# A vector engine's scale chain shortened from seven operations to six, and one gate placed between the halves of a minimum

## The chip, the cores and the metric

The kernel runs on one core of a Trainium2 chip. The metric is the device time of one execution in microseconds (us), the median of several runs. Five engines work side by side, each through its own list of instructions in order: TensorE (PE in the profile, with its weight loads as PEld), VectorE (DVE), ScalarE (ACT), GpSimd (POOL) and SyncE (SP), which here issues most of the transfers. They are held together by semaphores that the kernel writes out by hand.

## The reference, cut to what matters

One decoder step with 512 tokens of width 512 goes through self attention, strided cross attention, an MLP, a second attention, a grouped-query attention, and at last a mixture of experts: 8 experts, 2 chosen for each token, hidden width 1792. Only that last part is touched. Its weights are used after a 4-bit quantisation of groups of 128 values, and the quantisation is computed in the kernel:

```python
def qgroup(w):
    w2 = w.reshape(-1, GS)
    wmax = jnp.max(w2, -1, keepdims=True)
    wmin = jnp.min(w2, -1, keepdims=True)
    scales = jnp.clip(wmax - wmin, 1e-05, None) / QMAX
    base = jnp.clip(jnp.round(-wmin / scales), 0.0, QMAX)
    wq = (jnp.clip(jnp.round(w2 / scales) + base, 0.0, QMAX) - base) * scales
    return wq.reshape(shp)
...
for e in range(E):
    up = jax.nn.silu(hn @ qgroup(w1[e]).T) * (hn @ qgroup(w3[e]).T)
    moe = moe + rw[:, e:e + 1] * (up @ qgroup(w2[e]).T)
```

## The kernel before, in words

The experts' weights come in 112 tiles (14 slices of the hidden width, 8 experts each) of 128 partitions by 12 groups of 128 values, that is 1536 values a partition, through a ring of 8 tiles. The tokens are sorted by expert into 15 slots of 128 rows, and the slots are worked off in pairs: 8 pairs for each of the 14 slices, 112 in all, of which every eighth is a single slot (15 is odd). The loop runs over ticks (`phase_experts`, L1350). A tick takes one tile a step on through each engine and one pair of slots through the matmuls. Eight ticks, one slice of the hidden width, are called a lap here.

The tile's way in the ring:

- SP loads a tile. Six ticks ahead of its use, DVE takes its maximum (`extreme`, an instruction of L1153 over 12 groups) in the first half of the tick and its minimum in the second half. On every even tick DVE also computes the scales of the two tiles whose extremes are complete, 24 groups in one go: `scales_part`, parts 0 to 6 (L1536, L1540, L1542, L1544, L1546, L1548, L1550), each waiting on a semaphore for the part before, and spread over the tick between larger instructions. The last, L1550, releases ACT.
- ACT scales 11 of the 12 groups (L851); DVE does the twelfth itself (`own_scale` L1558 and `own_clip` L1566) and rounds the other 11 in one instruction (L857). POOL dequantises the tile (L863).
- PE turns the tile (`turn_unit`, L1819) through PSUM, and ACT copies it into the weights (`w13_unit` L1687, `w2_unit` L1694).

The pair's way: PE multiplies (`hidden`, L1832, 16 instructions for two slots, 8 for one); ACT takes the silu (`silu_pair`, L1700); DVE multiplies it with the other half (`gate`, L1577) and signals `gate_done`; in the next tick PE turns the result (`turn_up`, L1840, which waits for the gate), ACT copies it (`up_pair`, L1706, tile `a`), PE multiplies with the third matrix (`output`, L1851, which waits for that copy), and one tick later DVE adds the sum to the slots' rows (`add_pair`, L1588, waiting for `y_ready`).

DVE's order in a tick is written out in `first_half` (L1605) and `second_half` (L1616): add_pair; part 0; maximum of the tile six ahead; part 1; rounding; part 2 | own_scale; part 3; minimum and gate; part 4; own_clip; parts 5 and 6. Where the gate stands in the minimum is said by `GATE_AT` (L1332): with 6, the minimum is split into two instructions of 6 groups with the gate between them; with 0, the gate comes first and the minimum is one instruction of 12 groups. Seven pairs of a lap have 6 and the single slot has 0. The single slot's tick is an even one, so it has scale parts too. PE's order in a tick is at L1886: turn 8 blocks, turn_up, hidden, turn 4 blocks, output.

In the second half the few lines that matter are these:

```python
at = GATE_AT[pair % PAIRS]
if at > 0:
    extreme(tick + STATS, LO, ALU.min, slice(0, at))
gate(pair)
if at < BLK:
    extreme(tick + STATS, LO, ALU.min, slice(at, BLK))
part_of_scales(tick, 4)
```

Of the kernel before, what the change touches and what calls it, by code (L numbers as in the profile page):

```python
# [17 lines left out]
ALU = mybir.AluOpType  # L18
# [29 lines left out]
ROUND = 1.5 * 2.0 ** 23  # L48
ROUND_UP = 2.0 ** 23
# [1279 lines left out]


HIDDEN_AT, OUTPUT_AT = 5, 6
GATE_AT = (6, 6, 6, 6, 6, 6, 6, 0)  # L1332
ROWS_AT, SHARES_AT = 5, 2
NUMBER_FROM, ROWS_KNOWN_AT = 2 * TILES, 5 * TILES
OWN = 1
SCALE_PARTS = 7
STATS, SCALE_LAG, ROUND_LAG = 6, 3, 2


def pair_at(first, tick):  # L1340

    return tick - first if 0 <= tick - first < PAIRS * FT else None
# [7 lines left out]
def phase_experts(nc, g, dram, out):  # L1350
# [5 lines left out]
    with ExitStack() as ctx:  # L1356
# [66 lines left out]
        def live(u):  # L1423
            return 0 <= u < N
# [41 lines left out]
        def _(dve):  # L1466
# [63 lines left out]
            def scales_part(pair, part):  # L1530

                s = scales[pair % 4]
                hi, lo, scale, inv, base, shift = (s[:, i, :] for i in (HI, LO, SCALE, INV, BASE, SHIFT))
                if part == 0:
                    dve.wait_ge(extremes_done, 2 * pair + 2)
                    dve.tensor_tensor(scale, hi, lo, ALU.subtract).then_inc(scale_step, 1)  # L1536
                    return
                dve.wait_ge(scale_step, (SCALE_PARTS - 1) * pair + part)
                if part == 1:
                    dve.tensor_scalar(scale, scale, 1e-5, 1.0 / 15.0, ALU.max, ALU.mult).then_inc(scale_step, 1)  # L1540
                elif part == 2:
                    dve.reciprocal(inv, scale).then_inc(scale_step, 1)  # L1542
                elif part == 3:
                    dve.scalar_tensor_tensor(base, lo, -1.0, inv, ALU.mult, ALU.mult).then_inc(scale_step, 1)  # L1544
                elif part == 4:
                    dve.tensor_scalar(base, base, ROUND, ROUND, ALU.add, ALU.subtract).then_inc(scale_step, 1)  # L1546
                elif part == 5:
                    dve.tensor_scalar(base, base, 0.0, 15.0, ALU.max, ALU.min).then_inc(scale_step, 1)  # L1548
                else:
                    dve.tensor_scalar(shift, base, ROUND_UP, -1.0, ALU.add, ALU.mult).then_inc(scales_ready, 1)  # L1550

            def own_scale(u):

                if u % 2 == 0:
                    dve.wait_ge(scales_ready, u // 2 + 1)
                s = scales_in(u)
                for b in range(BLK - OWN, BLK):
                    ins = dve.tensor_scalar(tile[u % TILES][:, b, :], tile[u % TILES][:, b, :], s[:, INV, b:b + 1], s[:, SHIFT, b:b + 1],  # L1558
                                            ALU.mult, ALU.subtract)
                ins.then_inc(own_scaled, 1)  # L1560

            def own_clip(u):

                dve.wait_ge(own_scaled, u + 1)
                w = tile[u % TILES][:, BLK - OWN:, :]
                dve.tensor_scalar(w, w, ROUND_UP, ROUND_UP + 15.0, ALU.max, ALU.min).then_inc(rounded, 1)  # L1566
# [6 lines left out]
            def gate(pair):  # L1573
                n = len(slots_of(pair))
                dve.wait_ge(silu_done, pair + 1)
                wait(dve, up_turned, pair - 1)
                dve.tensor_tensor(up[pair % 2][:, 0:n, :], silu[pair % 2][:, 0:n, :], psH[pair % 2][:, 0:n, 1, :], ALU.mult)\  # L1577
                   .then_inc(gate_done, 1)
# [17 lines left out]
            def extreme(u, which, op, some=slice(0, BLK)):  # L1596
                if live(u) and u >= EARLY:
                    ring.extreme(dve, u, which, op, some)

            def part_of_scales(tick, part):  # L1600
                ahead = tick + STATS - 1
                if live(ahead) and ahead % 2 == 1:
                    scales_part(ahead // 2, part)
# [12 lines left out]
            def second_half(tick):  # L1616
                if live(tick + SCALE_LAG):
                    own_scale(tick + SCALE_LAG)
                part_of_scales(tick, 3)
                pair = pair_at(HIDDEN_AT, tick)  # L1620
                if pair is None:
                    extreme(tick + STATS, LO, ALU.min)
                else:
# [7 lines that stand above are left out]
                if live(tick + SCALE_LAG):  # L1631
                    own_clip(tick + SCALE_LAG)
                part_of_scales(tick, 5)
                part_of_scales(tick, 6)

            def both(tick):
                first_half(tick)
                second_half(tick)
# [6 lines left out]
            first_half(-2)  # L1645
            project(1)
            second_half(-2)
            project(2)
            first_half(-1)
            project(3)  # L1650
            second_half(-1)
            choose()
            place()
# [362 lines left out]
```

## Time and profile before

| | |
|---|---|
| median of 3 runs | 1490.93 us (1490.72 to 1492.51) |
| the profiled execution, its own time | 1486.68 us |
| its span, first to last instruction | 1484.9 us |
| mean granted TensorE clock | 0.953 |
| busy share of the span | PE 89%, DVE 78%, ACT 70%, PEld 63%, POOL 58% |
| the expert phase's loop in the span | some 722 to 1463 us |

Times of instructions are in us from the span's start. "Idle" of an instruction is what its engine waited just before it, and the arrow says what ended the wait. Two neighbouring DVE instructions overlap a little in the record (the next starts some hundredths before the one ahead ends), so the spacing from start to start is what an instruction takes of the engine, rather than its duration.

### The profile page before, as it was taken

The numbers are of one execution on the slowest core, as the hardware profiler recorded it, in microseconds if no ns is written. First come the engines' busy times: TensorE is split into PE (matmuls) and PEld (weight loads), VectorE is DVE, ScalarE is ACT, GpSimd is POOL, SyncE is SP. The second block draws the span as 40 slices with busy tenths as digits, with TensorE's granted clock in tenths as the row PEclk, the third lists the DMA queues.
The fourth block names the chain that finished last, engine by engine and source line by source line (L and its number), as shares of the span: only waits on it lengthen the run. The fifth ranks groups of instructions, "written<-read, shape, count | busy, mean of one in ns | idle before, by whom it ended". The sixth has DMA issues, their size and how long they took to land.

```text
span 1484.9 us, 26519 instructions
## 1 busy us (share of the span) xinstructions
PE 1320.3 (89%) x7536; PEld 936.7 (63%) x7536; DVE 1160.1 (78%) x2506; ACT 1045.8 (70%) x2621; POOL 864.6 (58%) x1747
## 2 busy tenths in 40 slices
PE   7898688799788878995799999999999999999993
PEld 3565355477445534854577777777777777777772
DVE  2686266788635547868999999999999999999833
ACT  1675365577345524736699999999999999999930
POOL 1355144366222302326778988778888888888852
PEclk9999899899899989996799999999999999999997
DMA  9020441443010000223534534333333333333114
GB/s 332 25 91 2 137 149 47 132 127 128 1 57 16 1 8 0 86 86 108 183 116 119 118 119 127 115 121 128 116 120 129 111 125 128 111 125 128 44 43 149
DMA packets 64982, 148.78 MB, mean 100 GB/s; under 512 B 11280, under 2 KB 34320, under 8 KB 64720
## 3 DMA queue, kind: packets, MB, share of 16 engines
q1 hardware_dynamic: 62752, 141.11, 29.3%
q0 software_dynamic: 2096, 6.04, 1.1%
q8 instruction: 65, 1.06, 0.3%
q14 instruction: 69, 0.57, 0.1%
HBM read 136.11 MB, written 11.02 MB: 99 GB/s over the span
## 4 chain that ended last, share of the span: by engine, by line
DVE 26%; PE 8%; ACT 8%; POOL 7%; issue 6%; DMA 0%; DVEq 0%; SPq 0%; POOLq 0%; ACTq 0%
DVE scales L1153 15%; POOL moe_tile L863 5%; ACT moe_tile L851 5%; PE moe_psH L1832 3%; DVE wT L857 2%; DVE oT_all L1588 2%; PE moe_psY L1851 2%; PE moe_psY L1866 1%; DVE moe_tile L857 1%; ACT moe_weights L1687 1%; POOL wT L863 1%; DVE moe_up L1577 1%; PE moe_psT L1819 1%; POOL sorted_in L1786 1%; ACT wT L851 1%
## 5 line engine op out<-in xcount | busy, mean ns | idle before, releaser
L863 POOL TENSOR_SCALAR moe_tile<-moe_tile,scales 128x128 f32<-128x128 f32 x672 | 304.8, 468 | 68.1 <-DVE moe_tile L857 67.9
L863 POOL TENSOR_SCALAR wT<-wT,scales 128x128 f32<-128x128 f32 x672 | 293.8, 451 | 57.6 <-DVE wT L857 57.2
L851 ACT ACTIVATE moe_tile<-moe_tile,scales 128x128 f32<-128x128 f32 x616 | 252.5, 493 | 24.8 <-DVE scales L1550 24.8
L851 ACT ACTIVATE wT<-wT,scales 128x128 f32<-128x128 f32 x616 | 252.1, 492 | 23.9 <-DVE scales L1550 23.9
L1832 PE MATMUL moe_psH<-moe_weights,wT 128*128 x840 | 216.8, 381 | 0.8 <-issue 0.8
L1832 PE MATMUL moe_psH<-moe_weights,moe_later 128*128 x840 | 215.6, 379 | 0.0
L1851 PE MATMUL moe_psY<-moe_weights,a 128*128 x420 | 201.5, 599 | 10.0 <-ACT a L1706 7.3
L1153 DVE TENSOR_REDUCE scales<-moe_tile 128x6 f32<-128x768 f32 (+1 forms) x164 | 202.4, 1234 | 0.2 <-issue 0.2
L1153 DVE TENSOR_REDUCE scales<-wT 128x12 f32<-128x1536 f32 (+1 forms) x149 | 200.2, 1344 | 0.0
L1832 PEld LDWEIGHTS moe_psH<-moe_weights,moe_later 128*128 128x128 f32 x840 | 159.7, 190 | 21.6
L1832 PEld LDWEIGHTS moe_psH<-moe_weights,wT 128*128 128x128 f32 x840 | 150.9, 190 | 17.7 <-issue 1.7
L1687 ACT ACTIVATE moe_weights<-moe_psT 128x1024 f32<-128x1024 f32 x112 | 113.0, 1009 | 17.9 <-PE moe_psT L1819 17.9
L1851 PEld LDWEIGHTS moe_psY<-moe_weights,a 128*128 128x128 f32 x420 | 71.4, 190 | 63.7 <-issue 63.3
L450 POOL TENSOR_SCALAR sa_shifted<-sa_shifted,sa_row_inv 128x512 f32<-128x512 f32 x64 | 47.3, 758 | 78.7 <-DVE sa_row_inv L442 78.7
L450 POOL TENSOR_SCALAR attn_shifted<-attn_shifted,attn_row_inv 128x128 f32<-128x128 f32 (+3 forms) x64 | 32.8, 532 | 91.7 <-DVE attn_row_inv L442 91.7
L1819 PEld LDWEIGHTS moe_psT<-ident,wT 128*128 128x128 f32 x448 | 55.0, 147 | 43.9 <-issue 28.8
L1819 PE MATMUL moe_psT<-ident,wT 128*128 128x128 f32 x448 | 61.7, 284 | 15.3 <-POOL wT L863 14.3
L1819 PEld LDWEIGHTS moe_psT<-ident,moe_tile 128*128 128x128 f32 x448 | 53.0, 143 | 32.4 <-issue 27.9
L1588 DVE TENSOR_TENSOR oT_all<-oT_all,moe_psY 128x1024 f32<-128x1024 f32 x52 | 63.0, 1211 | 4.6 <-PE moe_psY L1851 4.4
L1694 ACT ACTIVATE moe_weights<-moe_psV 128x512 f32<-128x512 f32 x112 | 66.2, 591 | 0.2
L450 POOL TENSOR_SCALAR ca_shifted<-ca_shifted,ca_row_inv 128x256 f32<-128x256 f32 x64 | 31.4, 510 | 59.0 <-DVE ca_row_inv L442 59.0
L473 ACT ACTIVATE sa_shifted<-sa_shifted,sa_least 128x512 f32<-128x512 f32 x64 | 45.7, 715 | 27.4 <-DVE sa_least L431 26.9
(405 smaller groups left out, 2764.6 us busy)
## 6 DMA issues: line engine op xcount, KB each, us to landing
wT<-w_moe_dram SPq DMA_DIRECT2D x56, 768.0 KB, 4.4
moe_tile<-w_moe_dram SPq DMA_DIRECT2D x56, 768.0 KB, 4.3
wT<-enc_dram SPq DMA_DIRECT2D x16, 512.0 KB, 7.3
mlp_raw<-w_mlp_dram SPq DMA_DIRECT2D x32, 256.0 KB, 3.5
blocks<-w_attn_dram SPq DMA_DIRECT2D x16, 320.0 KB, 2.9
sorted_in<-causal SPq DMA_DIRECT2D x1, 3840.0 KB, 21.9
wT<-key_mask_dram SPq DMA_DIRECT2D x1, 2048.0 KB, 13.2
w_v<-ca_wkv_dram SPq DMA_DIRECT2D x4, 512.0 KB, 3.6
```

The source lines that it names most:

```text
L450: pool.tensor_scalar(p, p, self.row_inv[:, u:u + 1], 1.0, ALU.mult, ALU.mult).then_inc(self.probs_ready, 1)
L473: act.activation(p, p, ACT.Exp, bias=self.least[:, u:u + 1], scale=-1.0, accum_out=self.row_sum[:, u:u + 1]).then_inc(self.exps_done, 1)
L851: ins = act.activation(out[:, b, :], w[:, b, :], ACT.Relu, bias=s[:, BASE, b:b + 1], scale=s[:, INV, b:b + 1])
L857: return dve.tensor_scalar(w, w, 15.0, ROUND_UP, ALU.min, ALU.add)
L863: ins = pool.tensor_scalar(w[:, b, :], w[:, b, :], s[:, SHIFT, b:b + 1], s[:, SCALE, b:b + 1], ALU.add, ALU.mult)
L1153: ins = dve.tensor_reduce(self.scales_in(u)[:, which, some], self.tile[u % TILES][:, some, :], AXX, op)
L1588: ins = dve.tensor_tensor(mine, mine, psY[:, 0:len(some), :], ALU.add)
L1687: act.activation(weights[:, at:at + W13].rearrange("p (c two n) -> p two c n", c=KC, two=2), psT[:, :, :].rearrange("p two (c n) -> p two ...
L1694: act.activation(weights[:, w2_at(f, e):w2_at(f, e) + D], psV[:, :], ACT.Copy).then_inc(w2_ready, 1)
L1819: ins = pe.transpose(to, tile[u % TILES][:, b, :], g["ident"][:, :])
L1832: ins = pe.matmul(psH[pair % 2][:, n, :, :].rearrange("p a n -> p (a n)"), tokens[c][:, s * P:(s + 1) * P], weights[:, ds(here + c * 2 * P ...
L1851: ins = pe.matmul(psY[:, n, :], upT[:, s, :], weights[:, ds(here + w2_at(f, 0), D)], start=True, stop=True)
```

## The change

The scale chain has six parts in place of seven. Before: the negated minimum times the inverse scale, rounded by adding and subtracting a large number, clipped to 0..15, and then the shift computed from it. After: the minimum, cut to at most 0, times the inverse scale; then one operation that cuts it at -15 and subtracts 2^23, which rounds it and is the shift already; then the base is won back from the shift. Part 4 still stands behind the minimum and part 5, now the last, behind own_clip; nothing stands behind it. And the single slot's gate gets 6 in `GATE_AT`, so that its tick's minimum is split with the gate between the halves.

```diff
-GATE_AT = (6, 6, 6, 6, 6, 6, 6, 0)
+GATE_AT = (6, 6, 6, 6, 6, 6, 6, 6)
...
-SCALE_PARTS = 7
+SCALE_PARTS = 6
...
                 elif part == 3:
-                    dve.scalar_tensor_tensor(base, lo, -1.0, inv, ALU.mult, ALU.mult).then_inc(scale_step, 1)
+                    dve.scalar_tensor_tensor(base, lo, 0.0, inv, ALU.min, ALU.mult).then_inc(scale_step, 1)
                 elif part == 4:
-                    dve.tensor_scalar(base, base, ROUND, ROUND, ALU.add, ALU.subtract).then_inc(scale_step, 1)
-                elif part == 5:
-                    dve.tensor_scalar(base, base, 0.0, 15.0, ALU.max, ALU.min).then_inc(scale_step, 1)
+                    dve.tensor_scalar(shift, base, -15.0, ROUND_UP, ALU.max, ALU.subtract).then_inc(scale_step, 1)
                 else:
-                    dve.tensor_scalar(shift, base, ROUND_UP, -1.0, ALU.add, ALU.mult).then_inc(scales_ready, 1)
+                    dve.tensor_scalar(base, shift, ROUND_UP, -1.0, ALU.add, ALU.mult).then_inc(scales_ready, 1)
...
                 part_of_scales(tick, 5)
-                part_of_scales(tick, 6)
```

## Rows read from the trace of the kernel before

**Rows 1.** The page's first part: busy us, share of the span, instructions.
```profile
PE 1320.3 (89%) x7536; PEld 936.7 (63%) x7536; DVE 1160.1 (78%) x2506; ACT 1045.8 (70%) x2621; POOL 864.6 (58%) x1747
```

**Rows 2.** Busy time by stretch: length, PE, PEld, DVE, ACT, POOL, clock, DMA share, GB/s.
```profile
1062.00:1114.00 52.00, 51.27 (x261) 39.77 (x260) 51.45 (x92) 49.04 (x120) 42.02 (x96) 1.00 0.36 122
...
1370.00:1422.00 52.00, 51.91 (x268) 40.54 (x267) 40.60 (x76) 47.67 (x116) 47.56 (x102) 1.00 0.14 46
```

**Rows 3.** Waits, 760 to 1370 us: who for whom, us, times, longest.
```profile
ACT moe_tile L851 <- DVE scales L1550: 19.9, 24, 1.9
ACT wT L851 <- DVE scales L1550: 18.4, 23, 1.7
PE moe_psY L1851 <- ACT a L1706: 7.3, 18, 0.9
```

**Rows 4.** DVE's waits before the single slot's gate, in order of time (start, us).
```profile
783.71 0.29 DVE L1577 TENSOR_TENSOR moe_up<-moe_silu,moe_psH 128x128 f32<-128x128 f32 x1 [0.39 <-ACT moe_silu L1700]
...
891.63 0.29 DVE L1577 TENSOR_TENSOR moe_up<-moe_silu,moe_psH 128x128 f32<-128x128 f32 x1 [0.40 <-ACT moe_silu L1700]
...
1363.61 0.29 DVE L1577 TENSOR_TENSOR moe_up<-moe_silu,moe_psH 128x128 f32<-128x128 f32 x1 [0.40 <-ACT moe_silu L1700]
```

**Rows 5.** The chain that ended last, after the last minimum: start, us, what.
```profile
1405.20 3.46 PE moe_psH L1832 x16
...
1411.90 1.73 PE moe_psH L1832 x8
...
1416.79 3.46 PE moe_psH L1832 x16
1422.64 3.46 PE moe_psH L1832 x16
```

**Rows 6.** DVE groups by form, 700 to 1484 us: the two last scale parts.
```profile
L1550 DVE TENSOR_SCALAR scales<-scales 128x24 f32<-128x24 f32 x53 | 13.3, 251 | 1.8
...
L1548 DVE TENSOR_SCALAR scales<-scales 128x24 f32<-128x24 f32 x53 | 11.0, 207 | 0.0
```

**Rows 7.** DVE in order of time, single slot's tick (1044.31) and the two after.
```profile
1044.31 1.21 DVE L1588 TENSOR_TENSOR moe_later<-moe_later,moe_psY 128x1024 f32<-128x1024 f32 x1
...
1048.46 0.17 DVE L1544 SCALAR_TENSOR_TENSOR scales<-scales 128x24 f32<-128x24 f32 x1
1049.03 0.29 DVE L1577 TENSOR_TENSOR moe_up<-moe_silu,moe_psH 128x128 f32<-128x128 f32 x1 [0.40 <-ACT moe_silu L1700]
1049.23 1.75 DVE L1153 TENSOR_REDUCE scales<-wT 128x12 f32<-128x1536 f32 x1
1050.89 0.17 DVE L1546 TENSOR_SCALAR scales<-scales 128x24 f32<-128x24 f32 x1
...
1056.17 0.40 DVE L1577 TENSOR_TENSOR moe_up<-wT,moe_psH 128x256 f32<-128x256 f32 x1
...
1062.30 0.42 DVE L1577 TENSOR_TENSOR moe_up<-moe_silu,moe_psH 128x256 f32<-128x256 f32 x1
1062.63 0.95 DVE L1153 TENSOR_REDUCE scales<-moe_tile 128x6 f32<-128x768 f32 x1
1063.50 0.35 DVE L1546 TENSOR_SCALAR scales<-scales 128x24 f32<-128x24 f32 x1
...
1063.89 0.17 DVE L1548 TENSOR_SCALAR scales<-scales 128x24 f32<-128x24 f32 x1
1064.10 0.24 DVE L1550 TENSOR_SCALAR scales<-scales 128x24 f32<-128x24 f32 x1
```

**Rows 8.** PE in order of time around the single slot's tick: its stops and turn_up.
```profile
1042.13 1.88 PE L1851 MATMUL moe_psY<-moe_weights,a 128*128 x4
...
1047.54 1.97 PE L1851 MATMUL moe_psY<-moe_weights,a 128*128 x4 [0.27 <-ACT a L1706]
...
1050.23 0.27 PE L1840 MATMUL moe_psU<-ident,moe_up 128*128 128x128 f32 x1
...
1056.63 0.44 PE L1840 MATMUL moe_psU<-ident,moe_up 128*128 128x128 f32 x2
```

## The prediction

> **What bounds the kernel now.** I read the busy shares first [rows 1]: PE 89%, DVE 78%, neither full over the whole span. The change touches only the expert phase, so the second view is the busy time by stretch [rows 2]. In one lap of that phase, 52 us long, PE is busy for 51.27, DVE for 51.45, ACT for 49.04. After 1370 us, when the last tile has had its minimum, DVE falls to 40.60 and PE rises to 51.91. So two engines stand near full, and the question is which of them sets the lap.
>
> The next two views decide that. The lap's length: the single slot's gate comes at 891.63 and, nine laps later, at 1363.61 [rows 4], so a lap takes (1363.61 - 891.63) / 9 = 52.44 us. PE's own need: in the chain that ended last, behind 1405 us, only PE's matmuls follow one another, and there a tick from hidden product to hidden product takes 6.70 us (1405.20 to 1411.90), the single slot's tick 4.89, the one behind it 5.85 [rows 5]. PE alone would need 6 x 6.70 + 4.89 + 5.85 = 50.94 us. So PE stands 1.50 us a lap, and the timeline shows where: around the single slot, whose tick is short for PE and not for DVE and ACT. Its output waits for the copy of ACT (0.27 shown at 1047.54), and turn_up at 1056.63 starts as the gate of 1056.17 + 0.40 = 1056.57 has ended [rows 7, 8]. DVE in the same lap shows one idle piece, 0.40 us before the single slot's gate [rows 4]. ACT is late because it waits for the last scale part: 19.9 + 18.4 = 38.3 us in 47 times [rows 3]; 18 outputs of PE wait for ACT in turn. DVE is the bound, and it reaches PE both by its gates and through ACT.
>
> The Trainium skill (Perfetto Trace Analysis, Identifying the Most-Contended Engine) says that matmul occupancy is a poor measure of what TensorE has left and that the busy time of weight loads should be read. By it PE would be busy for 39.77 of the 52 us and have 12 us of room; the matmuls' row of the tail gives 1.50. Both say that PE does not set the lap; the trace's room is the one that caps what can be won.
>
> **The change part by part.**
>
> *One operation fewer.* On an even tick the last parts run as L1548 at 1063.89 and L1550 at 1064.10, each bound to the one before [rows 7]. After the change part 4 has own_clip behind it, as now, and the last part follows that; one step of this spacing, 0.21 us, drops out between own_clip and the next add. The mean duration of the removed form is 207 ns [rows 6], the same. Bounds: 0 where DVE then waits for something else, 0.25 if it costs what L1550 does (251 ns [rows 6]). I take 0.21, the spacing and the duration both being of the very instruction. A lap has four even ticks: 0.84. The edited parts 3 and 4 and the last are operations of the same kind on the same 24 values; I cost their new constants at nothing, and if a form were dearer it would show in their mean. ACT gets the scales 0.21 earlier each time. No DMA and no queue of SP or POOL is passed.
>
> The Trainium skill (VectorE: DVE Perf Modes, The TRN2 errata) gives 58 cycles plus the elements over the mode's multiplier at 0.96 GHz, an estimate of (58 + 24) / 0.96 = 85 ns for such an operation at most. The row's 207 ns is more than twice that; by the page's price the four would give 0.34 a lap, by the row 0.84.
>
> *The single slot's gate.* Now: part 3 starts at 1048.46 and ends at 1048.63, DVE stands for 0.40, the gate starts at 1049.03, the whole minimum at 1049.23, part 4 at 1050.89 [rows 7]. Then: the first half of the minimum starts at 1048.63 at the latest and takes 0.87 (1062.63 to 1063.50), the gate starts at 1049.50 and takes 0.20 (1049.03 to 1049.23), the second half 0.87, and part 4 starts at 1050.57: 0.32 earlier. Of the 0.40 of waiting, 0.08 is paid for splitting (2 x 0.87 against 1.66). Bounds: -0.08, if the wait turns up again behind it, to 0.40, if the first half also overlaps the end of part 3. I take 0.32, since silu is there: the gate could start at 1049.03. The gate itself comes 0.47 later. Who waits for it is PE's turn_up at 1050.23, and the gate would end at 1049.50 + 0.29 = 1049.79, still 0.44 ahead. The second half of the minimum repeats two waits that are long met, and the parts that need this minimum come a tick later.
>
> *The sum.* DVE's lap falls by 4 x 0.21 + 0.32 = 1.16, to 51.28, which PE's 50.94 allows. But DVE can't use all of it, as it also waits for PE. The add at 1044.31 stands only 0.30 behind the end of the output it needs (1042.13 + 1.88 = 1044.01) [rows 7, 8]. A loop closes there: from this add over the single slot's tick to the gate of 1056.17, to turn_up, and through PE's unbroken ticks to the next such output. It is 52.44 - 0.30 = 52.14 now and holds one removed operation and the moved gate, so it falls by 0.53 to 51.61, a gain of 0.83. Between 0.83 and 1.16 I take 1.0 us a lap, as the 0.30 is of one lap.
>
> It counts where DVE sets the pace. Ten single-slot stretches from 891.63 to 1363.61 [rows 4] give 10 x 1.0 = 10. The two laps before them take 891.63 - 783.71 = 107.92 us, 3.04 longer than two ordinary ones, so something else holds them in part; for these and the first ticks together I count 2. Behind 1370 PE sets the pace [rows 5], and what PE has won stays. The sum is 12 us: 1486.68 - 12 = 1474.7 for the profiled execution. The median of the runs lies 4.25 above that execution, so the forecast against it is 1490.93 - 12 = 1478.9, taken as 1479.
>
> **The rivals.**
>
> *PE is the bound after all.* For it: PE's 51.27 busy of 52 [rows 2]; if the stops of PE come from ACT's own load (49.04 of 52) and not from DVE, an earlier DVE would only wait more. Against it: ACT's 38.3 us of waiting for DVE [rows 3]. It would leave 0 to 0.4 us a lap over 12 laps, 1486 to 1491.
>
> *The loop through PE gives way wholly.* If ordinary ticks let DVE run ahead and every stop of PE closes, the lap goes to 50.94, 1.50 x 12 = 18 us: 1473. Against it: DVE's own sum stops at 51.28.
>
> *The gate's wait only moves.* If the single slot's gate finds its silu late again, the 0.40 stays and the split's 0.08 is paid: 0.84 - 0.08 = 0.76 a lap over 11 laps' worth, 8 us, 1483. Against it: silu came 0.47 ahead of the new place.
>
> *Slower: the later gate holds PE.* The place is turn_up of the single slot. If the gate ends behind PE's arrival there, PE, then the copy on ACT, then the single slot's output are late. It decides once PE gets there more than 0.44 us earlier relative to DVE than now. PE's 0.27 stop before it may vanish, which leaves 0.17. If this path set the whole lap, the lap would grow by at most the gate's 0.47: 12 x 0.47 = 5.6, to 1496.5. Against it: DVE is itself 0.21 to 0.84 earlier in the lap by then.
>
> **How the numbers follow.** A change under 0.2%, 3 us, can't be told from none in a measurement of this kernel. Forecast (gain 8.5 to 16) 0.68; PE's floor reached 0.06; the wait only moves 0.06; PE bound after all 0.14, of which 0.06 with a gain above 3 us; slower 0.06. So faster is 0.68 + 0.06 + 0.06 + 0.06 = 0.86, the same 0.08, slower 0.06. The range goes from PE's floor, 1473, to 1486, where the bound-by-PE case begins; it leaves out that case's larger part and the slower one, under 0.2.
>
> **What the profile of the changed kernel would show.** The idle piece before the single slot's gate is gone, and that tick has two minima of 6 groups of some 0.94 us. From own_clip one scale part leads to the next add. The gates of the single slot stand 51.3 to 51.6 us apart in place of 52.44. ACT's wait for the last scale part shrinks, and PE's stops at L1851 behind ACT fall below 7.3 us. PE's tail of 6.70 us a tick is as it was. The forecast is wrong if the lap stays above 52.1 with DVE now idle at its gates or adds (PE or ACT is the bound), or if turn_up of the single slot shows a wait for the gate (the slower case).

## The result and the profile after

| | before | after |
|---|---|---|
| median | 1490.72 us (5 runs, 1485.39 to 1492.51) | 1474.52 us (5 runs, 1472.24 to 1477.61) |
| the profiled execution | 1486.68 us | 1472.24 us |
| its span | 1484.9 us | 1470.5 us |

The ratio to the kernel before is 0.9898, 95% interval 0.9877 to 0.9919: some 15 us less. The forecast was 12 us less. Measured again beside other kernels, six runs, the changed kernel gave 0.9922 (0.9903 to 0.9941).

The shares of the whole span again say little. In the page's first part of the changed kernel DVE has 44 instructions and 11 us of work less than in [rows 1]:

```profile
PE 1314.8 (89%) x7536; PEld 936.5 (64%) x7536; DVE 1149.1 (78%) x2462; ACT 1049.6 (71%) x2621; POOL 866.6 (59%) x1747
```

The stretch that stood in [rows 2], now of the changed kernel (length, PE, PEld, DVE, ACT, POOL, clock, DMA share, GB/s):

```profile
1062.00:1114.00 52.00, 51.90 (x268) 40.54 (x267) 51.75 (x90) 50.34 (x123) 43.11 (x98) 1.00 0.37 128
```

PE's matmuls fill 51.90 of 52 us, as they did in the tail before. Of the waits of 760 to 1370 us in [rows 3] these are left, and DVE's is new:

```profile
ACT moe_tile L851 <- DVE scales L1549: 10.5, 21, 1.2
ACT wT L851 <- DVE scales L1549: 10.1, 24, 0.9
...
DVE moe_later L1587 <- PE moe_psY L1849: 1.7, 7, 0.3
...
PE moe_psY L1849 <- ACT a L1704: 0.6, 1, 0.6
```

ACT waits for the last scale part for 20.6 us in place of 38.3, PE's output for ACT's copy for 0.6 in place of 7.3. The new wait is that of DVE's add for PE. The single slot's tick, which [rows 7] showed, now reads so in DVE's timeline:

```profile
1088.12 1.22 DVE L1587 TENSOR_TENSOR moe_later<-moe_later,moe_psY 128x1024 f32<-128x1024 f32 x1 [0.25 <-PE moe_psY L1849]
...
1092.35 0.17 DVE L1545 SCALAR_TENSOR_TENSOR scales<-scales 128x24 f32<-128x24 f32 x1
1092.44 0.94 DVE L1153 TENSOR_REDUCE scales<-wT 128x6 f32<-128x768 f32 x1
1093.30 0.27 DVE L1576 TENSOR_TENSOR moe_up<-moe_silu,moe_psH 128x128 f32<-128x128 f32 x1
1093.50 0.94 DVE L1153 TENSOR_REDUCE scales<-wT 128x6 f32<-128x768 f32 x1
1094.36 0.16 DVE L1547 TENSOR_SCALAR scales<-scales 128x24 f32<-128x24 f32 x1
1094.44 0.21 DVE L1565 TENSOR_SCALAR moe_tile<-moe_tile 128x128 f32<-128x128 f32 x1
1094.57 0.17 DVE L1549 TENSOR_SCALAR scales<-scales 128x24 f32<-128x24 f32 x1
1094.66 1.21 DVE L1587 TENSOR_TENSOR moe_later<-moe_later,moe_psY 128x1024 f32<-128x1024 f32 x1
```

The 0.40 us of idle before the gate is gone. From part 3 to part 4 the tick takes 1094.36 - 1092.35 = 2.01 us, before it took 1050.89 - 1048.46 = 2.43 [rows 7]. The 0.25 before the add at 1088.12 is the new wait. And the chain that ended last, which before ran through DVE, ACT and POOL by turns, shows what sets the lap now (start, us, what):

```profile
1086.37 1.73 PE moe_psY L1849 x4
1088.10 0.02 issue
1088.12 0.04 DVE moe_later L1587
...
1093.30 0.27 DVE moe_up L1576
...
1099.37 0.42 DVE moe_up L1576
1099.78 0.04 issue
1099.83 0.44 PE moe_psU L1838 x2
1100.27 3.49 PE moe_psH L1830 x16
```

From the output of PE to the add, through DVE's single-slot tick and the one behind it to the next pair's gate, from there to turn_up, and then, without a gap, through PE's ticks: the loop that the prediction named is the chain itself.

Where the 14.4 us of the two spans went can be counted from gate to gate of the single slot. The first of them moved from 783.71 to 783.08 (0.63); the change didn't win that, because the first pair's gate had moved by 0.93 already (738.24 to 737.31), and from it to the single slot's the ticks take 45.77 where they took 45.47. The two laps behind it, 107.92 us before, take 887.73 - 783.08 = 104.65 (3.27). The nine laps of 52.44 take 1350.35 - 887.73 = 462.62, where they took 471.98 (9.36). The lap into the tail falls from 51.71 to 50.64 (1.07). Together 14.33, of which 13.7 lie in the laps. The first and the last of these gates in the changed kernel's timeline, without a wait:

```profile
783.08 0.28 DVE L1576 TENSOR_TENSOR moe_up<-moe_silu,moe_psH 128x128 f32<-128x128 f32 x1
...
887.73 0.27 DVE L1576 TENSOR_TENSOR moe_up<-moe_silu,moe_psH 128x128 f32<-128x128 f32 x1
...
1350.35 0.27 DVE L1576 TENSOR_TENSOR moe_up<-moe_silu,moe_psH 128x128 f32<-128x128 f32 x1
```

Behind the first two, the lap is 51.40 us (eight laps from 939.14 to 1350.35), 1.04 less than 52.44.

### The profile page after: what moved, and what is told of

Same layout as the page of the kernel before. It is cut to its first block, busy times and chain, and to the rows that moved or that the text cites. A ratio compares the mean times of both kernels' runs of the same rounds, so it can differ in the third digit from the quotient of the medians.

```text
span 1470.5 us, 26487 instructions
## 1 busy us (share of the span) xinstructions
PE 1314.8 (89%) x7536; PEld 936.5 (64%) x7536; DVE 1149.1 (78%) x2462; ACT 1049.6 (71%) x2621; POOL 866.6 (59%) x1747
## 4 chain that ended last, share of the span: by engine, by line
PE 39%; DVE 12%; issue 3%; POOL 1%; DMA 0%; ACT 0%; SPq 0%; DVEq 0%; POOLq 0%
PE moe_psH L1830 19%; PE moe_psY L1849 10%; DVE scales L1153 6%; PE moe_psT L1817 4%; PE moe_psV L1817 2%; DVE moe_tile L857 2%; PE moe_psY L1864 1%; PE moe_psU L1838 1%; DVE moe_up L1576 1%; POOL moe_tile L863 0%; DVE wT L857 0%; DMA moe_weights<-by_token 0%; DVE x L1664 0%; PE moe_psY L1809 0%; DVE scales L1536 0%
## 5 line engine op out<-in xcount | busy, mean ns | idle before, releaser
L851 ACT ACTIVATE wT<-wT,scales 128x128 f32<-128x128 f32 x616 | 252.1, 492 | 14.5 <-DVE scales L1549 14.4
L1153 DVE TENSOR_REDUCE scales<-wT 128x6 f32<-128x768 f32 (+1 forms) x161 | 202.1, 1255 | 0.0
```

What stands on the lines that cost most here:

```text
L851: ins = act.activation(out[:, b, :], w[:, b, :], ACT.Relu, bias=s[:, BASE, b:b + 1], scale=s[:, INV, b:b + 1])
L1153: ins = dve.tensor_reduce(self.scales_in(u)[:, which, some], self.tile[u % TILES][:, some, :], AXX, op)
```

## The experiments

Runs of one kernel differ by up to some 12 us here, more than most effects, so each lap below is the mean of eight, read from the trace between the single slot's gates from about 940 to 1350 us; the time beside it says whether the whole agrees.

### The six operations alone

```diff
-GATE_AT = (6, 6, 6, 6, 6, 6, 6, 6)
+GATE_AT = (6, 6, 6, 6, 6, 6, 6, 0)
```

(against the changed kernel). Expected:

> The changed kernel with the single slot's gate back ahead of its minimum; the six-part chain stays. My theory: each even tick is 0.27 us shorter than before (7.07 to 6.80, in ticks with two slots), the 0.40 us of idle before the single slot's gate stays. DVE's own lap 52.44 - 4 x 0.27 = 51.36, the loop from the add through the single slot's tick to turn_up and back through PE 52.14 - 0.27 = 51.87, so a lap of 51.4 to 51.9, and a total 7 to 11 us below before (0.5% to 0.75%). Rival (the gate did it, the removed operation is hidden): a lap of 52.2 or more, under 3 us.

Measured: a lap of (1354.58 - 941.16) / 8 = 51.68 us, 0.76 below before; median 1477.75 us, ratio to before 0.9934 (0.9906 to 0.9962). The shorter chain does the larger part alone. One thing was not as expected: the idle before the single slot's gate shows once between 880 and 1345 us and not in every lap. The gate's wait is short by itself now, some 0.09 a lap in place of 0.40. That fits ACT's own rows, where the wait for the last scale part falls from 2.98 to 1.95 us a lap, so that the silu can come sooner; no run parts the two:

```profile
1095.93 0.17 DVE L1545 SCALAR_TENSOR_TENSOR scales<-scales 128x24 f32<-128x24 f32 x1
1096.19 0.29 DVE L1576 TENSOR_TENSOR moe_up<-moe_silu,moe_psH 128x128 f32<-128x128 f32 x1
1096.39 1.75 DVE L1153 TENSOR_REDUCE scales<-wT 128x12 f32<-128x1536 f32 x1
```

From part 3 to the gate it is 0.26 us here and 0.57 in [rows 7].

### The gate alone

```diff
-GATE_AT = (6, 6, 6, 6, 6, 6, 6, 0)
+GATE_AT = (6, 6, 6, 6, 6, 6, 6, 6)
```

(against the kernel before). Expected:

> The kernel before, with seven parts, and only the single slot's gate moved between the halves of its minimum. My theory: the 0.40 us of idle goes and no other wait takes its place; DVE's lap 52.44 - 0.42 = 52.02, even ticks of other pairs stay at 7.07; a total 4 to 6 us below before (0.3% to 0.4%). Rival (the wait only moves): lap within 0.1 of 52.44, the total within 2 us of before.

Measured: a lap of (1360.89 - 945.17) / 8 = 51.97 us, 0.47 below before; median 1482.45 us, ratio 0.9963 (0.9944 to 0.9983). No wait of DVE's gates is left between 880 and 1345 us: the wait didn't move, it went. Apart, the two parts give 0.76 and 0.47, together 1.04 and not their sum of 1.23. Two things overlap there: the shorter chain alone already takes some 0.31 of the 0.40 that the moved gate takes, and in the changed kernel DVE's add waits for PE, 0.25 in the tick shown above.

### Seven operations in another order

The kernel before with the moved gate, and its seven parts kept; only their places differ:

```diff
...
                     gate(pair)
+                    part_of_scales(tick, 4)
                     if at < BLK:
                         extreme(tick + STATS, LO, ALU.min, slice(at, BLK))
-                part_of_scales(tick, 4)
+                part_of_scales(tick, 5)
                 if live(tick + SCALE_LAG):
                     own_clip(tick + SCALE_LAG)
-                part_of_scales(tick, 5)
                 part_of_scales(tick, 6)
```

> The kernel before with the gate moved as in the change, and its seven parts kept, but set so that none stands directly behind the part it waits for: the fifth part behind the gate, the sixth behind the minimum, own_clip, then the seventh. Theory of waiting: what the change removed is mostly the wait of one part for the part right ahead of it, the operation itself costs 0.09 from start to start; even ticks come to 6.89 in place of 6.80 in the changed kernel and 7.07 before, a lap of 51.4 to 51.7, a total within 4 us above the changed kernel. Theory of the count: an operation costs its 0.27 wherever it stands; even ticks stay near 7.07, the lap near 52.0, the total 8 us or more above the changed kernel.

Measured: a lap of (1349.98 - 937.34) / 8 = 51.58 us, ordinary even ticks of mostly 6.87 or 6.92; median 1476.67 us, ratio 0.9930 (0.9909 to 0.9952). So the same number of operations with the same semaphores, placed so that none stands right behind the one it waits for, brings the lap from 51.97 to 51.58, and leaving one out brings it another 0.18 down to 51.40. But the 0.18 is not what the operation cost. From add to add, as means over the same eight laps (us):

| | the four even ticks | the tick ahead of the single slot's | lap |
|---|---|---|---|
| seven, old order, gate moved | 27.57 | 6.12 | 51.97 |
| seven, new order | 27.14 | 6.14 | 51.58 |
| six (the changed kernel) | 26.62 | 6.50 | 51.40 |

On DVE's even ticks the order wins 0.43 and the operation left out 0.52. Of the 0.52 the changed kernel gives 0.36 back in the tick ahead of the single slot's, at whose end the add waits for PE; with seven in the new order DVE has next to no idle time, 0.01 us a lap.

The end of an ordinary even tick in the three kernels. First with the seven in their old order (the gate moved):

```profile
1076.02 0.17 DVE L1546 TENSOR_SCALAR scales<-scales 128x24 f32<-128x24 f32 x1
1076.11 0.41 DVE L1566 TENSOR_SCALAR wT<-wT 128x128 f32<-128x128 f32 x1
1076.43 0.19 DVE L1548 TENSOR_SCALAR scales<-scales 128x24 f32<-128x24 f32 x1
1076.65 0.24 DVE L1550 TENSOR_SCALAR scales<-scales 128x24 f32<-128x24 f32 x1
1076.80 1.21 DVE L1588 TENSOR_TENSOR oT_all<-oT_all,moe_psY 128x1024 f32<-128x1024 f32 x1
```

Then the seven in the new order:

```profile
1079.41 0.18 DVE L1546 TENSOR_SCALAR scales<-scales 128x24 f32<-128x24 f32 x1
1079.51 0.94 DVE L1153 TENSOR_REDUCE scales<-wT 128x6 f32<-128x768 f32 x1
1080.37 0.30 DVE L1548 TENSOR_SCALAR scales<-scales 128x24 f32<-128x24 f32 x1
1080.58 0.21 DVE L1566 TENSOR_SCALAR moe_tile<-moe_tile 128x128 f32<-128x128 f32 x1
1080.72 0.26 DVE L1550 TENSOR_SCALAR scales<-scales 128x24 f32<-128x24 f32 x1
1080.89 1.21 DVE L1588 TENSOR_TENSOR moe_later<-moe_later,moe_psY 128x1024 f32<-128x1024 f32 x1
```

And the changed kernel, with six:

```profile
1119.59 0.17 DVE L1547 TENSOR_SCALAR scales<-scales 128x24 f32<-128x24 f32 x1
1119.67 0.41 DVE L1565 TENSOR_SCALAR wT<-wT 128x128 f32<-128x128 f32 x1
1119.99 0.19 DVE L1549 TENSOR_SCALAR scales<-scales 128x24 f32<-128x24 f32 x1
1120.10 1.21 DVE L1587 TENSOR_TENSOR oT_all<-oT_all,moe_psY 128x1024 f32<-128x1024 f32 x1
```

In the old order L1550 starts 0.22 behind L1548, as L1548 has ended and 0.03 of idle has passed, and the add 0.15 behind L1550; the changed kernel has 0.11 for its last part. In the new order the parts don't get cheaper as a whole: L1546 takes 0.10 there, but L1548 0.21 and L1550 0.17, and over the eight laps all seven parts take 3.93 us a lap where they took 3.90. What the order won is 0.13 of DVE's idle time and 0.30 of `own_clip` (L1566), which waits for no scale part. Its groups between 940 and 1350 us, first in the old order, then in the new:

```profile
L1566 DVE TENSOR_SCALAR wT<-wT 128x128 f32<-128x128 f32 x32 | 8.3, 259 | 0.0
L1566 DVE TENSOR_SCALAR moe_tile<-moe_tile 128x128 f32<-128x128 f32 x32 | 8.1, 253 | 0.0
...
L1566 DVE TENSOR_SCALAR wT<-wT 128x128 f32<-128x128 f32 x32 | 6.9, 216 | 0.0
L1566 DVE TENSOR_SCALAR moe_tile<-moe_tile 128x128 f32<-128x128 f32 x31 | 6.7, 216 | 0.0
```

In the old order 13 of 64 last 0.41 or more in place of 0.21, as at 1076.11 above; in the new order none does. POOL dequantises at that moment:

```profile
1075.99 0.44 POOL L863 TENSOR_SCALAR wT<-wT,scales 128x128 f32<-128x128 f32 x1
```

The `own_clip` of 1076.11 starts some 0.33 ahead of the end of this instruction of POOL and ends 0.08 behind it. In the kernels before, gate alone, seven spaced and changed, 42 of 256 are long in these laps; each starts 0.33 to 0.35 ahead of the end of POOL's instruction and ends 0.08 to 0.10 behind it, and of the other 214, which start elsewhere in it, none lasts more than 0.24. So the expected lap came true, but the theory behind it, that the removed time is a part's wait for the part ahead, is borne out for 0.13 of the 0.39. The rest went with where `own_clip` falls beside POOL; no run moved POOL's work to test it.

### The add behind half of the maximum

The changed kernel; in the single slot's tick the add stands later:

```diff
+                late = pair is not None and pair % PAIRS == PAIRS - 3
-                if pair is not None:
+                if pair is not None and not late:
                     add_pair(pair)
                 part_of_scales(tick, 0)
-                extreme(tick + STATS, HI, ALU.max)
+                if late:
+                    extreme(tick + STATS, HI, ALU.max, slice(0, BLK // 2))
+                    add_pair(pair)
+                    extreme(tick + STATS, HI, ALU.max, slice(BLK // 2, BLK))
+                else:
+                    extreme(tick + STATS, HI, ALU.max)
```

> The changed kernel, where in the single slot's tick the add no longer stands first but between two halves of the maximum, 1.0 us later. My theory: the lap of 51.40 of the changed kernel is set by the loop through PE (the add waits 0.25 us for the output just ahead); with that wait gone DVE's own sum sets it, 50.94 of work plus 0.08 for one more split: a lap of 51.0 to 51.2, 2 to 5 us below the changed kernel. Rival (the lap is set by DVE's or ACT's work and the 0.25 is only where the slack shows): the wait turns up at another add or gate, the lap stays at 51.4 or grows by the split's 0.08.

Measured: a lap of (1351.03 - 942.32) / 8 = 51.09 us, 0.31 below the changed kernel. That shows that the wait for PE held the 51.40, and not DVE's own work: with one more split on DVE (an estimated 0.08) and that wait gone, the lap is shorter. What holds 51.09 isn't told apart: DVE's idle time is 0.08 a lap, PE shows no idle piece, and PE's own need worked out from the tail is 50.94. In the whole it can't be told from the changed kernel (median 1473.83 us, ratio 0.9901, 0.9870 to 0.9931), because the first two laps grow from 52.51 and 52.14 to 53.21 and 52.93. There DVE waits once for a tile's transfer, 0.82 of the 1.5 that the two laps grow; seven spaced and the late gate show such a wait too, 0.5 and 0.3, the other kernels none:

```profile
814.82 1.75 DVE L1153 TENSOR_REDUCE scales<-moe_tile 128x12 f32<-128x1536 f32 x1 [0.82 <-DMA moe_tile<-w_moe_dram]
```

### The gate behind the whole minimum

The slower rival at its place: the single slot's gate later still.

```diff
-GATE_AT = (6, 6, 6, 6, 6, 6, 6, 6)
+GATE_AT = (6, 6, 6, 6, 6, 6, 6, 12)
```

> The changed kernel with the single slot's gate behind the whole minimum: no split, the gate 0.8 us later. The slower rival of the prediction tried at its place: PE's turn_up of the single slot now finds the gate late. My theory: PE stops there by about 0.6 us, but it has 0.3 of stops behind that place anyway, so the lap goes from 51.40 to 51.4 to 51.8. Rival (the single slot's path through PE is slack): no stop at turn_up, the lap at 51.3.

Measured: a lap of (1352.95 - 938.87) / 8 = 51.76 us, 0.36 above the changed kernel; one run, 1474.65 us. PE stops where the prediction said it would:

```profile
1094.39 0.33 PE L1838 MATMUL moe_psU<-ident,moe_up 128*128 128x128 f32 x1 [0.42 <-DVE moe_up L1576]
```

So the mechanism of the slower rival exists; with the gate in the middle it is not reached.

### The row numbers one lap later

POOL issues eight small transfers (row numbers) between the tiles 16 to 23, in the two laps that are longer than the rest. Two kernels, before and changed, with

```diff
-NUMBER_FROM, ROWS_KNOWN_AT = 2 * TILES, 5 * TILES
+NUMBER_FROM, ROWS_KNOWN_AT = 3 * TILES, 5 * TILES
```

> The kernel before, with POOL's eight row-numbering transfers issued with tiles 24 to 31 in place of 16 to 23, that is one lap later. Theory (the long laps at the start are made by these transfers, behind which POOL dequantises just while DVE's last small operations run): the lap of 54.4 us moves on by one; the first lap, 783 to 838 before, comes to 52.4 to 53.0. Rival (the start of the loop makes them long): the laps stay 54.4 and 53.5.

> The changed kernel with the same shift of POOL's eight transfers by one lap. Theory: the first lap comes to 51.4 to 51.8 in place of 52.51, so that between the two shifted kernels the first lap gains 1.0 (as an ordinary lap does) and not 1.9, and the lap onto which the transfers move gains 1.4 to 1.9. Rival: the first lap still gains 1.9 between the two kernels, wherever the transfers are.

Measured, the first four laps: 52.45, 54.43, 53.72, 52.67 us in the kernel before and 51.96, 52.42, 52.87, 51.32 in the changed one (one run each, 1487.88 and 1476.37 us). Where the transfers were not moved the four are 54.41, 53.51, 52.46, 52.72 and 52.51, 52.14, 51.41, 51.40. The long lap moves with the transfers, and so does the large gain: 1.90 in the first lap at their old place, 2.01 in the second at their new one. The lap behind it, in which the last two transfers fall, gains 1.37 at the old place and 0.85 at the new. The rival falls. My number for the first lap failed: it gains 0.49 and not 1.0.

### Both later: the add, and every second tile

The kernel with the later add, and POOL's eight transfers spread over 16 tiles:

```diff
-                if 0 <= n < 2 * TT:
+                if 0 <= n < 4 * TT and n % 2 == 0:
+                    n = n // 2
```

> The changed kernel with the single slot's add between the halves of its maximum, and POOL's eight row-numbering transfers issued on every second tile, 16 to 30, in place of every one. If the transfers are what makes the first two laps long, both come to 51.1 to 52.0 in place of 52.51 and 52.14, the later laps to 51.1 as in the run with the add alone; 3 to 6 us below the changed kernel, 16 to 21 below the one before (1.1% to 1.4%). Rival (POOL's eight transfers cost the same wherever they stand): the first two laps together stay near 104.6, at most 3 us below the changed kernel.

Measured: the first three laps 51.76, 51.97 and 51.60 us, then 51.06; median 1473.42 us, ratio 0.9893 (0.9869 to 0.9917), within the spread of the changed kernel's. To tell them apart both ran side by side:

> The changed kernel as it is, beside the next on the same chip: a ratio to the kernel before within 0.988 to 0.992 and, in the trace, laps of 51.4 after the first two. Nothing is told apart by this run alone; it is what the next is compared with.

> The kernel with the later add and the spread transfers once more, beside the changed kernel. By the traces it needs 3.4 us less from the first single slot's gate to the last (657.97 against 661.40 us): if that is all, a median 2 to 5 us (0.15% to 0.35%) below the changed kernel's of this call. Rival (what the expert phase wins is lost ahead of it or behind it): the medians within 1 us.

Measured on one chip, six runs each: the changed kernel 1474.03 us (1469.60 to 1476.13), the other 1470.37 us (1466.35 to 1473.32), ratios to before 0.9922 (0.9903 to 0.9941) and 0.9900 (0.9881 to 0.9919). The two intervals overlap, so the runs alone don't settle it; the medians differ by 3.7 us, and the traces, from the first single slot's gate to the last, by 661.44 - 658.22 = 3.22 us. I take it as a version that probably beats the changed kernel by about 0.2%; against the later add alone it wasn't run side by side.

## Why the prediction was right, and where its terms were off

*DVE bounds, through its gates and through ACT.* Right: with less work on DVE, ACT's wait for the scales and PE's stops behind ACT's copy fell to 20.6 and 0.6 us, and the run with the later add shows that the wait of DVE on PE is what then held the lap.

*The lap.* Forecast between 51.28 and 51.61, taken as 1.0 less; measured 51.40, 1.04 less. Two of its terms were too small and made up for by the loop. The removed operation was put at 0.21, its spacing from the one ahead; it took 0.27 off an even tick (7.07 to 6.80), as the add behind it also came closer, and 0.27 is above the upper bound of 0.25 that I had set. The moved gate was put at 0.32; it took 2.43 - 2.01 = 0.42, since the first half of the minimum overlaps part 3, as the bound of 0.40 assumed; that too is a little above its bound. DVE's own lap would be 52.44 - 4 x 0.27 - 0.42 = 50.94, by chance the same as PE's own need. The loop from the add at 1044.31 gives 52.14 - 0.27 - 0.42 = 51.45 with the same sizes, and 51.40 was measured. The smaller of the two gains was the one to take; I took a value between them, and the undersized terms hid that: that 1.0 comes so near 1.04 is luck.

*The count of laps.* The sum took ten laps from 891.63 to 1363.61, where there are nine, as its own division by nine says. The lap into the tail, which the sum left out, gained 1.07 and stood in for the tenth; that is luck as well.

*The first laps.* This term was mis-sized: 2 us for the two laps before 891.63 and the first ticks, measured 3.27 for the laps; the first ticks won nothing (45.77 us from the first pair's gate, 45.47 before). I read the laps' length as a sign that something else holds them in part. The shifted transfers show the opposite: the lap with most of them gains nearly twice as much as an ordinary one. In these ticks the small operations last longer, and so the removed one cost more: in the first lap the scale parts take 5.48 us from start to start where the later laps have 3.99, in the changed kernel 4.14 and 3.06. In the kernel before, at the end of such a tick:

```profile
825.62 0.45 DVE L1546 TENSOR_SCALAR scales<-scales 128x24 f32<-128x24 f32 x1
825.98 0.57 DVE L1566 TENSOR_SCALAR moe_tile<-moe_tile 128x128 f32<-128x128 f32 x1
826.46 0.50 DVE L1548 TENSOR_SCALAR scales<-scales 128x24 f32<-128x24 f32 x1
826.99 0.39 DVE L1550 TENSOR_SCALAR scales<-scales 128x24 f32<-128x24 f32 x1
827.30 1.21 DVE L1588 TENSOR_TENSOR moe_later<-moe_later,moe_psY 128x1024 f32<-128x1024 f32 x1
```

L1548 to L1550 is 0.53 here and 0.21 in [rows 7]. POOL is dequantising behind such a transfer at that moment (issued at 822.5, the dequantising from 824.12 on). The Trainium skill (SBUF — State Buffer, Who interferes with whom) says that VectorE and GpSimd share a pair of ports as an exclusive lock, which such operations of VectorE can need; the long `own_clip`s, which end 0.08 to 0.10 behind the end of POOL's instruction, agree with it. But POOL dequantises beside these operations in ordinary ticks too, so what the transfers change would be where in its instructions they fall. No run here took POOL's work away from beside them, so the mechanism stays open.

*The rivals.* PE as the bound with nothing to win: no. Its busy time of 51.90 of 52 looks as if nothing were left, but the tail's ticks (50.94 a lap) leave 0.46, and the later add took 0.31 of it. The wait only moves: no, the gate alone gives 0.47 a lap. The later gate holds PE: true of a gate 0.8 us later, not of this one.

*What the changed profile was to show* was all there: no idle before the single slot's gate, two minima of 0.94 in its tick, one part between own_clip and the add, no stop of PE at its turn_up.

## What to carry to other kernels

Where two engines are both nearly full, follow the loop that runs through both: from the wait that has the least slack, around and back to itself; a change is worth what it takes off that loop, and DVE's busy sum alone promised half a microsecond a lap too much. A chain of small dependent operations can be made cheaper by order alone: spreading it between other instructions won 0.39 of a lap's 52 us. Leaving an operation out won more on DVE, 0.52, but the lap kept only 0.18 of it, as the loop through PE then held it. And ask of such a gain which operations got shorter: here it was mostly one beside the chain. And an instruction that waits for another engine can be moved behind work that waits for nothing, until the wait is gone.

## What was not expected

In the old order L1550, which waits for the part right ahead of it, starts 0.22 us behind that part on the mean, and L1540, which has a whole maximum between it and the part it waits for, lets the next instruction start after 0.08. Yet spreading the chain left the seven parts at 3.9 us a lap. The Trainium skill (VectorE: DVE Perf Modes, The DRAIN you can't avoid) says that a semaphore between chained operations costs nothing extra and that (Rules for kernel authors) the count of operations is what to reduce. Here the same seven operations with the same semaphores took 0.43 a lap less of DVE's even ticks in another order, and one operation less another 0.52: the count counts, and so does the order, though 0.03 of idle before each L1550 is all that the semaphore itself shows. The estimate of 85 ns that I had worked out from the Trainium skill (VectorE: DVE Perf Modes, The TRN2 errata) and set against the row's 207 is near the 0.08 from start to start of L1540.

And the runs' spread lies ahead of the change: the first single slot's gate falls between 779.63 us and 789.49 us in the traces of kernels whose phases ahead of the experts are the same, while the ordinary laps of one trace repeat within some 0.3 us, those of the kernel before within 0.5.
